# Sending the six copies of k from ScalarE's DMA queue instead of SyncE's

## The diff under test

The copies of q stay on SyncE. Those of k are issued by ScalarE, behind its other work of a step, one in each of six steps, and in the order 3, 4, 5, 0, 1, 2 while q goes 0 to 5. The steps at which the sending begins move from 34 and 7 to 32 and 0 for the two halves; for the first image ScalarE's issues stand at steps -49 and -32.

```diff
-REP, REP_FIRST = [34, 7], [-44, -40]
+REP, REP_FIRST, REP_FIRST_K = [32, 0], [-44, -40], [-49, -32]
...
-                    for i, (dst, part) in enumerate(((qr, Q_PART), (kr, K_PART))):
-                        sp.wait_ge(qk_parts, 4 * b + 2 * half + i + 1)
-                        for g in range(PARTS):
-                            sp.dma_start(dst[HD * g:HD * (g + 1), HH * half:HH * (half + 1), :],
-                                         split[:, i, part[g], half, :]).then_inc(rep[half], 16)
+                    sp.wait_ge(qk_parts, 4 * b + 2 * half + 1)
+                    for g in range(PARTS):
+                        sp.dma_start(qr[HD * g:HD * (g + 1), HH * half:HH * (half + 1), :],
+                                     split[:, 0, Q_PART[g], half, :]).then_inc(rep[half], 16)
...
+                for half in range(2):
+
+                    b, n = it + 1 - half, t - REP[half]
+                    if 0 <= step - REP_FIRST_K[half] < PARTS:
+                        b, n = 0, step - REP_FIRST_K[half]
+                    elif not 0 <= n < PARTS or not 1 <= b < B:
+                        continue
+                    g = (n + 3) % PARTS
+                    if n == 0:
+                        act.wait_ge(qk_parts, 4 * b + 2 * half + 2)
+                        if b:
+                            act.wait_ge(st_full, STEPS * b - (STEPS // 2 if half == 0 else 0))
+                    nc.scalar.dma_start(kr[HD * g:HD * (g + 1), HH * half:HH * (half + 1), :],
+                                        split[:, 1, K_PART[g], half, :]).then_inc(rep[half], 16)
```

## The computation

```python
qkv = jnp.einsum('bysd,ed->byse', x, w_qkv) + b_qkv
q, k, v = jnp.split(qkv.reshape(B, S, 16, 48).transpose(0, 2, 1, 3), 3, axis=-1)
logits = jnp.einsum('bhqd,bhkd->bhqk', q, k) / math.sqrt(16)
vals = jnp.einsum('bhqk,bhkd->bhqd', jax.nn.softmax(logits, axis=-1), v)
...
h = h + _L0_attn_ref(_layernorm(h))   # decayed linear attention
h = h + _L0_ffn_ref(_layernorm(h))    # low-rank feed-forward
```

## Where the time went without the edit

| what | value |
|---|---|
| median of 3 runs | 536.28 us |
| the profiled execution | 541.17 us, span 539.4 us |
| mean granted TensorE clock, share of full | 0.94 |
| busy: TensorE, its weight load, VectorE, ScalarE, GpSimd | 85%, 43%, 62%, 46%, 18% |
| chain that ended last: DMA `kr<-split`; issues of the copies on SyncE | 7.8%; 6.0% |
| copies of q, 48 of 128 KB: issue to landing, median | 4.9 us |
| copies of k, 48 of 128 KB: issue to landing, median | 7.6 us |
| copies into `qblk`, 12 of 128 KB, 32 partitions each | 2.5 us |

### Its profile

The page is one execution under the profiler, slowest core; times in us unless marked ns, Lnnn a source line. Parts: engine busy times, 40 slices in busy tenths (PEclk is TensorE's granted clock), DMA queues, the critical chain, the costliest instruction groups (busy, mean ns, idle before and its releaser), DMA issues.

```text
span 539.4 us, 7029 instructions
## 1 busy us (share of the span) xinstructions
PE 460.3 (85%) x2494; PEld 231.4 (43%) x2494; DVE 334.7 (62%) x705; ACT 248.2 (46%) x435; POOL 96.0 (18%) x92
## 2 busy tenths in 40 slices
PE   5368998798999979896999978997999787888687
PEld 2223332224566433333665443343644325653444
DVE  3858767487566698176666795477587715344722
ACT  1216756375653346673663446663434563211121
POOL 8416016004320021023310030001000300000200
PEclk9759999799899999998999999998999998899878
DMA  3995309119010730066010900091100000000101
GB/s 112 105 145 131 134 2 106 11 43 116 2 41 2 86 32 1 1 125 72 12 29 2 117 2 0 21 120 18 41 1 2 1 1 0 19 21 2 39 1 39
DMA packets 19658, 23.67 MB, mean 44 GB/s; under 512 B 3100, under 2 KB 17576, under 8 KB 19368
## 3 DMA queue, kind: packets, MB, share of 16 engines
q1 hardware_dynamic: 19624, 23.23, 27.3%
HBM read 6.31 MB, written 2.10 MB: 16 GB/s over the span
## 4 chain that ended last, share of the span: by engine, by line
PE 58%; DVE 17%; DMA 9%; SPq 6%; issue 4%; ACT 4%; POOL 1%; POOLq 0%; DVEq 0%; ACTq 0%
PE ps L455 32%; PE mx_ps L455 9%; PE pv_ps L455 8%; DMA kr<-split 8%; PE st_ps L455 7%; DVE negmax L1130 6%; SPq L399 6%; PE ps L491 1%; DVE bst L869 1%; DMA hn<-xt 1%; DVE h L1052 1%; ACT probs L833 1%; DVE qkf L995 1%; PE ps L526 1%; DVE z_low L1045 1%
## 5 line engine op out<-in xcount | busy, mean ns | idle before, releaser
L833 ACT ACTIVATE probs<-st_ps 128x512 f32<-128x512 f32 x256 | 145.7, 598 | 134.6 <-PE st_ps L455 133.0
L1130 DVE TENSOR_REDUCE negmax<-mx_ps 128x1 f32<-128x512 f32 x256 | 165.8, 682 | 66.4 <-PE mx_ps L455 65.1
L455 PE MATMUL mx_ps<-kr,qr 96*128 96x512 bf16 x256 | 103.3, 406 | 38.6 <-DMA kr<-split 26.4
L455 PE MATMUL st_ps<-qr,kr 98*128 98x512 bf16 x256 | 99.0, 390 | 2.8 <-ACT probs L833 1.9
L455 PEld LDWEIGHTS mx_ps<-kr,qr 96*128 96x128 bf16 x256 | 24.9, 99 | 120.9 <-DVE negmax L1130 64.3
L455 PE MATMUL pv_ps<-probs,vaug 128*32 128x512 f32 x512 | 72.3, 639 | 0.0
L455 PEld LDWEIGHTS st_ps<-qr,kr 98*128 98x128 bf16 x256 | 25.0, 99 | 22.4 <-ACT probs L833 11.6
L995 DVE TENSOR_TENSOR qkf<-ps,rpack 128x512 f32<-128x512 f32 x32 | 21.7, 687 | 19.8 <-PE ps L455 19.3
L1219 POOL TENSOR_TENSOR grs<-gvar,mhalf 128x2 f32<-128x2 f32 x4 | 2.8, 690 | 150.7 <-DVE gvar L1032 150.7
L1190 POOL TENSOR_TENSOR vaug<-vstage,fpack 128x512 f32<-128x512 f32 x8 | 10.7, 1331 | 90.6 <-PE pv_ps L455 90.6
L455 PE MATMUL ps<-qblk,hid 128*128 128x512 f32 x48 | 25.6, 624 | 0.0
(11 more groups left out here) (212 smaller groups left out, 724.8 us busy)
## 6 DMA issues: line engine op xcount, KB each, us to landing
qr<-split SPq DMA_DIRECT2D x48, 128.0 KB, 4.9
kr<-split SPq DMA_DIRECT2D x48, 128.0 KB, 7.6
hn<-xt SPq DMA_DIRECT2D x4, 512.0 KB, 4.7
hid<-weights SPq DMA_DIRECT2D x1, 1920.0 KB, 10.9
qblk<-hid SPq DMA_DIRECT2D x12, 128.0 KB, 2.5
out_dram<-hn SPq DMA_DIRECT2D x6, 256.0 KB
rpack<-rest SPq DMA_DIRECT2D x1, 1223.0 KB, 5.4
hid<-front_weights SPq DMA_DIRECT2D x1, 512.0 KB, 3.8
```

The source lines that it names most:

```text
L455: return nc.tensor.matmul(o, a, b, start=start, stop=stop, skip_group_check=check)
L833: nc.scalar.activation(probs[:, kt % 2, j, :], st_ps[:, step % 2, :], ACT.Exp).then_inc(exp_done, 1)
L1130: nc.vector.tensor_reduce(negmax[:, n % 2, m % GS:m % GS + 1], mx_ps[:, m % 2, :], AX, ALU.max, negate=True).then_inc(max_done, 1)
```

## Measured

| | median | runs | range |
|---|---|---|---|
| before | 536.36 us | 4 | 536.26 to 541.05 |
| with the change | 548.75 us | 4 | 544.87 to 550.98 |

A forecast was written before the change was run, and what follows sets the result against it. TensorE bounds the kernel, but at the change its row-maximum products wait for k copies. Four later waits save 8 us, the first about 1, 2 to 3 are lost elsewhere: some 6.5 us off, 530 us, range 523 to 537.5.

The forecast's parts named there:

- the four later waits: TensorE's waits for k copies after 60 us, 16.2 us in all: each to shrink by about 2 us, 8 together.
- the last landing comes 4 to 5 us earlier: In each half's q and k copies: two queues into different 16-partition groups lift part of the 126 GB/s limit.
- the first [wait] by about 1: At the first image, TensorE's wait shrinks by about 1 us, as its k copies only wait for their data.
- The step that priced ScalarE's issues: Six issues per half, up to 3.6 us between exponentials, give back about half the gain where ScalarE is busy.
- The other side: Engines' own 1 KB packet rate sets 126 GB/s; k lands no sooner, ScalarE pays 48 issues: near 539 us; slower 0.19.

## Looking back

### Why the prediction was wrong

**The main cause.** The largest cause that the traces show is a lost order: the change took away an order that the single queue had kept. When SyncE issued everything, the first image's first half of k stood ahead of the next image's x and of q's second half. With k on ScalarE's queue SyncE sent those two 3.9 us earlier, and they shared the transfer engines with the copies that TensorE was waiting for. The first row-maximum product started at 35.15 us instead of 30.07, the first score step (the first 128x512 block of scores) at 56.76 instead of 51.18; that is 5.58 of the 9.88 us by which the last score step is late. With only the first image's k moved, the product started at 35.18 us and the kernel took 544.19 us, beside 540.85 for the kernel before; with that one image put back, the product started at 30.06 us and the kernel took 544.19 us, 4.6 less than the whole change; with x and q's second half held back until k had landed, at 30.86 us although ScalarE issued k; with q's second half alone held back, at 32.35 us. The later images paid nothing of this back, since with two queues the last landing came no earlier (the four later waits of TensorE add up to 15.6 us, where they were 16.2), and in measured time they lost about as much again, for a reason that stays open (below).

**The step "the last landing comes 4 to 5 us earlier": this failed.** The prediction took part of the 126 GB/s, the rate at which the copies drained, for a limit of the destination, which copies into two groups of 16 partitions would lift, and counted 8 us of gain in the four later waits; they shrank from 16.2 to 15.6 us. First issue to first product took 16.07 us instead of 16.41 in the stretch that it looked at. In the four later halves that TensorE waits for, the twelve copies took 15.2 to 16.4 us from first issue to last landing in the three traces with one queue, and 15.4 to 16.6 us in the four with two. The comparison with copies into 32 partitions that landed in 2.5 us misled: those were four at a time, of 2 KB rows instead of 1 KB rows, and left no queue behind them. The packet records point to a price per packet: in the trace of the kernel before, a packet of 1 KB took 0.142 us and one of 2 KB 0.147. Eight packets of 1 KB on each of 16 engines make an estimated 8 x 0.142 = 1.14 us a copy, where one landed every 1.11 us. With two queues in flight, into two groups of partitions, a 1 KB packet took 0.143 and 0.148 us. This agrees with the Trainium skill, page "DMA: Bandwidth & Descriptors", section "Issuing engines are not separate DMA queues": copies run on the same 16 engines whoever starts them, so that several issuers save only the time of issuing.

**The step "the first [wait] by about 1", a gain of 1 us at the first image: this failed, and brought the largest loss that the traces show.** The wait grew by 5.4 us, from 11.3 to 16.7 us of TensorE's idle time. The prediction saw that these copies wait for their data, but not what else SyncE would send once it no longer issued k in between. The diff shows it: x and q's second half come right behind q's first half in SyncE's order. Before, the last copy of k's first half landed at 30.02 us and x at 31.86; after, x landed at 28.96 and k at 35.10. The Trainium skill, page "DMA: Bandwidth & Descriptors", section "Queues, rings and completion order", says that an engine goes round between the queues it has work for, a packet at a time; that the landings of q's second half and k's first half interleave in this trace (31.48, 33.10, 33.62, 35.10 us) agrees.

**The step that priced ScalarE's issues: mis-sized.** The prediction gave back about half of the gain, where ScalarE is busy, for 3.6 us of issuing in each half. An issue takes 0.55 to 0.6 us in most cases on ScalarE's queue, but runs beside its exponentials. With 36 tiny copies added at the same steps to the kernel before, the ratio was 0.9999 (0.9956 to 1.0042). In the two halves where nothing waited before, and 1 to 2 us were to be lost, the copies took 15.9 us instead of 15.3, and nothing waited for them after the change either.

**The other side was half right.** The prediction's strongest counter-case, that the engines' own rate for 1 KB packets sets the 126 GB/s, fits the rates and the packet times; with ScalarE paying for 48 issues it was to end near 539 us. That payment was not seen, and what went beyond it is the lost order, which the counter-case did not list, and the open part.

**What stays open.** The first image's k alone on ScalarE measured 0.44% (0.01 to 0.88), the later images' alone 0.64% (0.23 to 1.04), together 1.1% of the 2.0% (1.2 to 2.8); the kernel before also ran about 4 us faster in the runs beside the change than in the later ones. At the same granted clock of 0.937 the kernel before took 540.76 to 543.37 us in seven runs, the first image's k alone 544.48 and 544.49, and the later images' alone 543.42 to 544.82 in three.

What the later images lose is only partly explained. In the changed kernel the last landing came 0.2 to 0.3 us later in three of the four halves that were waited for, and with q's second half held back, in a trace whose clock losses equal those of before, all the later copies together cost 0.75 us; both are less than 0.64%, which is about 3.5 us. With the first image's k back on SyncE, 2.8 of the 3.1 us by which the span is longer lie at a half-clock stretch of 13.65 us instead of 6.82, after a similar wait of TensorE (5.76 and 5.45 us idle). Such a stretch of 13.65 us stands in three of the four traces with the later images' k on ScalarE, but also in one of the three with it on SyncE, so the traces don't settle whether the change brings it. What ScalarE's waits for old scores cost was not tested.

### What to carry to other kernels

Before a part of a queue's transfers goes to a second issuer, list what the first will now send earlier, and whether something waits for what that overtakes: an order that came free with one queue has to be kept by a wait, or the urgent copies must go first. Where the last landing lies far behind the last issue, and the rate is level, issuing faster brings nothing. The packet times here (0.142 us for 1 KB, 0.147 for 2 KB) suggest fewer, larger packets; no run here tried them. And a hold that protects one consumer must be checked against the next: keeping x back brought the first product to 30.86 us, but x came 7 us later and the first score step was still 4.89 us late.

### What the runs showed of the hardware

- Copies of 128 KB in rows of 1 KB into 16 partitions drained at one per 1.10 to 1.13 us (about 118 GB/s) with one queue, and at one per 1.11 to 1.14 us with a second queue writing another group of 16 partitions, in three of the four later halves that are waited for, over seven traces. In the fourth, where x's load is issued within half a microsecond of the first copy, it was 0.96 to 1.03 us with one queue and 0.89 to 1.02 with two.
- The packet records of the kernel before give a mean of 0.142 us for a packet of 1 KB (82 to 97 us, k and q) and 0.147 us for one of 2 KB (150.7 to 156.6 us, `qblk`): nearly the same time for twice the bytes. With two queues (89 to 104 us) a 1 KB packet took 0.143 and 0.148 us.
- ScalarE's DMA issues, mostly 0.51 to 0.6 us each, ran in its queue while it computed: one at 233.35 us, of 0.51 us, beside exponentials from 233.41 us on, and 36 of them changed the time by a ratio of 0.9999 (0.9956 to 1.0042).
- The granted clock falls to 0.5 of full speed (1.2 GHz) around waits for k's copies, and the half-clock stretch can differ in length behind the same idle time: TensorE had idled for 5.45 us both in the kernel before, where the stretch lasted 6.82 us, and with the first image's k alone on ScalarE, where it lasted 13.65. Before, over 95 to 103 us, and after, over 102 to 116 us (the last three columns are granted clock, DMA share, GB/s):

```profile
95.00:103.00 8.00, 5.72 (x21) 1.92 (x21) 2.08 (x5) 1.19 (x2) 0.00 (x0) 0.57 0.09 8
```

```profile
102.00:116.00 14.00, 11.77 (x40) 3.83 (x41) 5.01 (x10) 3.58 (x6) 0.00 (x0) 0.51 0.05 5
```

Between score steps 40 and 48 the two traces differ by 2.75 us, with 5.45 us of idle time ahead of the stretch before and 5.66 after.
